# Both heads of a pair in one step of the attention, and a new order of calls

### Which function is being tuned?

```python
def compute_features(z, omega, quad_nodes, quad_weights):      # z: B, 16 heads, T, 8
    zn = z / norm(z)
    proj = einsum('bhtd,rhdm->rbhtm', zn, omega)                # 2 nodes x 32 features
    poly = proj ** 2 * inv_sqrt_m
    prf = exp(clip(proj * sqrt_2s - s, -20.0, 20.0)) * inv_sqrt_m
    return poly * prf * sqrt(quad_weights)                      # B, H, T, 64

def attention_a(x, ...):
    q, k, v = split(x @ w_qkv.T + b_qkv)
    qf, kf = compute_features(q), compute_features(k)
    # causal linear attention: out[t] = sum_{s<=t} (qf[t].kf[s]) v[s] / sum_{s<=t} qf[t].kf[s]
    ...
    return out @ w_out.T + b_out

x = x + attention_a(layernorm(x), ...)
x = x + ffn(layernorm(x), ...)        # fp4 quantised: down(q(silu(gate(q(x))) * up(q(x))))
x = x + attention_b(layernorm(x), ...)  # selective scan, 256 channels x 16 states, then gelu and glu
x = x + ffn(layernorm(x), ...)
return x                              # x: 16 sequences x 256 tokens x 128 channels, f32
```

### What was edited?

Scores, mask, copy and context are one call for a pair. The semaphores count pairs instead of heads. `scores` issues the large matmul of both heads and then the small one of both; `context` goes over the two blocks k with the heads inside. The mask is one 128x512 operation over two banks, the copy one 128x256. All engines get a new order of calls, from the start of the kernel to its end; below are the parts of the orders that the prediction speaks of.

```diff
-        s_ps = events("a_scores_in_psum", 2 * PAIRS)
-        s_diag_done = events("a_scores_masked", 2 * PAIRS)
-        s_cross_done = events("a_scores_cross", 2 * PAIRS)
-        ctx_ps = events("a_context_in_psum", 2 * PAIRS)
+        s_ps = events("a_scores_in_psum", PAIRS)
+        s_diag_done = events("a_scores_masked", PAIRS)
+        s_cross_done = events("a_scores_cross", PAIRS)
+        ctx_ps = events("a_context_in_psum", PAIRS)
...
-            def cross(b, j, h):
-
-                n, m = PAIRS * b + j, 2 * (PAIRS * b + j) + h
-
-                act.wait_ge(s_ps.sem, m + 1)
-                act.wait_ge(s_diag_done.sem, m + 1)
+            def cross(b, j):
+
+                n = PAIRS * b + j
+                act.wait_ge(s_ps.sem, n + 1)
+                act.wait_ge(s_diag_done.sem, n + 1)
                 if n >= S_BUFFERS:
-                    act.wait_ge(ctx_ps.sem, m + 1 - 2 * S_BUFFERS)
-                act.activation(s_sb[:, n % S_BUFFERS, h, P:SEQ], bank[:, SCORE_BANK + h, P:SEQ],
+                    act.wait_ge(ctx_ps.sem, n + 1 - S_BUFFERS)
+                act.activation(s_sb[:, n % S_BUFFERS, :, P:SEQ],
+                               bank[:, SCORE_BANK:SCORE_BANK + 2, P:SEQ],
                                ACT.Copy).then_inc(s_cross_done.sem, 1)
 
             def copy_context(b):
-                act.wait_ge(ctx_ps.sem, ctx_ps.at(b, 2 * PAIRS))
+                act.wait_ge(ctx_ps.sem, ctx_ps.at(b, PAIRS))
...
             square_qk(0)
+            copy_v(1)
             copy_qk(1)
-            copy_v(1)
-            square_qk(1)
             log_norm(0)
             root_norm(0)
+            square_qk(1)
+            exp_a_log()
             log_norm(1)
-            exp_a_log()
             root_norm(1)
             copy_znt(0)
-            copy_znt(1)
             features_in(0, 0)
             features_in(0, 1)
-            copy_ffn_weights()
+            copy_znt(1)
+            cross(0, 0)
             features_in(0, 2)
             features_in(0, 3)
-            cross(0, 0, 0)
-            cross(0, 0, 1)
+            copy_ffn_weights()
+            cross(0, 1)
...
             decay_in(1, 9)
+            gelu(0)
             decay_in(1, 10)
             decay_in(1, 11)
+            gate_tanh(0)
             decay_in(1, 12)
             decay_in(1, 13)
             decay_in(1, 14)
             decay_in(1, 15)
-            gelu(0)
-            gate_tanh(0)
+            ffn_normalise(0, 1)
             gelu(1)
-            ffn_normalise(0, 1)
+            x_magic(0, 1)
             gate_tanh(1)
-            x_magic(0, 1)
             copy_xqt(0, 1)
...
-                    dve.wait_ge(s_ps.sem, 2 * (n + 1 - SLOT_BUFFERS))
+                    dve.wait_ge(s_ps.sem, n + 1 - SLOT_BUFFERS)
...
-            def mask(b, j, h):
-
-                n, m = PAIRS * b + j, 2 * (PAIRS * b + j) + h
-                dve.wait_ge(s_ps.sem, m + 1)
+            def mask(b, j):
+
+                n = PAIRS * b + j
+                dve.wait_ge(s_ps.sem, n + 1)
                 if n >= S_BUFFERS:
-                    dve.wait_ge(ctx_ps.sem, m + 1 - 2 * S_BUFFERS)
+                    dve.wait_ge(ctx_ps.sem, n + 1 - S_BUFFERS)
                 dve.tensor_tensor(
-                    s_sb[:, n % S_BUFFERS, h].rearrange("p (k t) -> p k t", t=P)[:, 0:3:2],
-                    bank[:, SCORE_BANK + h, 0:SEQ + P].rearrange("p (k t) -> p k t", t=P)[:, 0:3:2],
-                    causal[:].unsqueeze(1).broadcast_to([P, TILES, P]), ALU.mult
+                    s_sb[:, n % S_BUFFERS].rearrange("p h (k t) -> p h k t", t=P)[:, :, 0:3:2],
+                    bank[:, SCORE_BANK:SCORE_BANK + 2, 0:SEQ + P].rearrange(
+                        "p h (k t) -> p h k t", t=P)[:, :, 0:3:2],
+                    causal[:].unsqueeze(1).unsqueeze(1).broadcast_to([P, 2, TILES, P]), ALU.mult
                 ).then_inc(s_diag_done.sem, 1)
...
             sum_squares(0)
-            round_weights(4)
-            sum_squares(1)
-            round_weights(5)
             round_weights(6)
             round_weights(7)
+            sum_squares(1)
+            scale_qk(0)
+            round_weights(8)
             scale_weights()
-            round_weights(8)
-            scale_qk(0)
             scale_qk(1)
             clip(0, 0)
             features(0, 0)
             clip(0, 1)
             features(0, 1)
-            mask(0, 0, 0)
+            mask(0, 0)
...
-            def scores(b, j, h):
-                n, m = PAIRS * b + j, 2 * (PAIRS * b + j) + h
+            def scores(b, j):
+
+                n = PAIRS * b + j
                 if n == 0:
                     pe.wait_ge(v_done.sem, v_done.at(0, TILES))
                 pe.wait_ge(feat_done.sem, n + 1)
                 if n:
 
-                    pe.wait_ge(s_diag_done.sem, m - 1)
-                    pe.wait_ge(s_cross_done.sem, m - 1)
-                f = feat[PH * h:PH * (h + 1), n % SLOT_BUFFERS]
-                pe.matmul(bank[:, SCORE_BANK + h, 0:SEQ], f[:, SEQ:SEQ + P], f[:, 0:SEQ],
-                          start=True, stop=True)
-                pe.matmul(bank[:, SCORE_BANK + h, SEQ:SEQ + P], f[:, SEQ + P:], f[:, P:SEQ],
-                          start=True, stop=True).then_inc(s_ps.sem, 1)
-
-            def context(b, j, h):
-
-                n, m = PAIRS * b + j, 2 * (PAIRS * b + j) + h
+                    pe.wait_ge(s_diag_done.sem, n)
+                    pe.wait_ge(s_cross_done.sem, n)
+                for h in range(2):
+                    f = feat[PH * h:PH * (h + 1), n % SLOT_BUFFERS]
+                    pe.matmul(bank[:, SCORE_BANK + h, 0:SEQ], f[:, SEQ:SEQ + P], f[:, 0:SEQ],
+                              start=True, stop=True)
+                for h in range(2):
+                    f = feat[PH * h:PH * (h + 1), n % SLOT_BUFFERS]
+                    last = pe.matmul(bank[:, SCORE_BANK + h, SEQ:SEQ + P], f[:, SEQ + P:],
+                                     f[:, P:SEQ], start=True, stop=True)
+                last.then_inc(s_ps.sem, 1)
+
+            def context(b, j):
+
+                n = PAIRS * b + j
                 if j == 0:
                     pe.wait_ge(v_done.sem, v_done.at(b, TILES))
                     if b:
                         pe.wait_ge(att_done.sem, att_done.at(b, 0))
-                pe.wait_ge(s_diag_done.sem, m + 1)
-                pe.wait_ge(s_cross_done.sem, m + 1)
-                head = heads_of(j)[h]
-                side, quarter, below = head // 8, head % 8 // 2, head % 2
-                first = CPITCH * head - CROWS * below
+                pe.wait_ge(s_diag_done.sem, n + 1)
+                pe.wait_ge(s_cross_done.sem, n + 1)
                 for k in range(TILES):
-                    columns = vext[:, b, k].rearrange("p h e -> p (h e)")[:, first:first + CTILE]
-                    o = bank[CTILE * quarter:CTILE * (quarter + 1), CONTEXT_BANK,
-                             SEQ * side + P * k:SEQ * (side + 1)]
-                    scored = s_sb[:, n % S_BUFFERS, h]
-                    last = pe.matmul(o, columns, scored[:, 0:SEQ] if k == 0 else scored[:, SEQ:],
-                                     start=(k == 0 and below == 0), stop=(k == 1 and below == 1))
+                    for h in range(2):
+                        head = heads_of(j)[h]
+                        side, quarter, below = head // 8, head % 8 // 2, head % 2
+                        first = CPITCH * head - CROWS * below
+                        columns = vext[:, b, k].rearrange(
+                            "p h e -> p (h e)")[:, first:first + CTILE]
+                        o = bank[CTILE * quarter:CTILE * (quarter + 1), CONTEXT_BANK,
+                                 SEQ * side + P * k:SEQ * (side + 1)]
+                        scored = s_sb[:, n % S_BUFFERS, h]
+                        last = pe.matmul(o, columns,
+                                         scored[:, 0:SEQ] if k == 0 else scored[:, SEQ:],
+                                         start=(k == 0 and below == 0),
+                                         stop=(k == 1 and below == 1))
                 last.then_inc(ctx_ps.sem, 1)
...
             transpose_zn(0)
-            transpose_zn(1)
             project(0, 0)
             project(0, 1)
+            transpose_zn(1)
+            scores(0, 0)
+            project(0, 2)
+            project(0, 3)
             ffn_weights()
-            project(0, 2)
-            scores(0, 0, 0)
-            project(0, 3)
-            scores(0, 0, 1)
+            scores(0, 1)
             project(0, 4)
             project(0, 5)
-            scores(0, 1, 0)
-            scores(0, 1, 1)
+            context(0, 0)
+            scores(0, 2)
             project(0, 6)
-            context(0, 0, 0)
-            scores(0, 2, 0)
-            scores(0, 2, 1)
-            context(0, 0, 1)
-            context(0, 1, 0)
-            context(0, 1, 1)
-            scores(0, 3, 0)
-            context(0, 2, 0)
-            scores(0, 3, 1)
-            scores(0, 4, 0)
```

(258 more changed lines are left out.)

54 lines of the change are left out of this document (22 added, 32 removed).

### Where does the old version spend its time?

One profiled execution on the slowest core, in us unless ns is written; L12 is line 12 of the kernel. 1 busy time (PEld: TensorE's weight loads), 2 busy tenths in 40 slices (PEclk: granted clock), 3 DMA queues, 4 the chain that ended last, 5 costly groups with the idle time before them and its releaser, 6 DMA issues.

```text
span 226.0 us, 2299 instructions; the slowest of 8 cores (222.0 to 226.0 us)
## 1 busy us (share of the span) xinstructions
PE 159.6 (71%) x573; PEld 84.0 (37%) x573; DVE 162.3 (72%) x315; ACT 115.0 (51%) x259; POOL 78.4 (35%) x118
## 2 busy tenths in 40 slices
PE   2670399999999996827634578784867677486545
PEld 0320345565465663615313236321212224243324
DVE  6288545655466686136976989999999996559980
ACT  0669177626766511325685639598435460342230
POOL 3705500001314105050006777175757762220700
PEclk9996569999999996785985596969697999557967
DMA  3850000000000000000059960049800000000001
GB/s 95 202 103 0 0 0 0 3 3 0 0 3 1 0 3 0 0 1 0 1 56 130 323 242 0 0 119 269 352 9 0 1 0 0 0 0 0 1 3 46
DMA packets 7679, 11.12 MB, mean 49 GB/s; under 512 B 2537, under 2 KB 5490, under 8 KB 7666
## 3 DMA queue, kind: packets, MB, share of 16 engines
q1 hardware_dynamic: 7122, 10.71, 18.1%
q10 hardware_dynamic: 544, 0.26, 0.4%
HBM read 10.64 MB, written 0.33 MB: 49 GB/s over the span
## 4 chain that ended last, share of the span: by engine, by line
PE 39%; DVE 27%; issue 10%; ACT 10%; POOL 6%; DMA 5%; DVEq 0%; SPq 0%; POOLq 0%; ACTq 0%
PE bank L1595 7%; PE bank L1630 7%; PE bank L1608 6%; DVE state L1306 5%; DMA c_row<-b_and_c_rows 5%; DVE drive L1295 4%; PE bank L1739 2%; PE bank L1695 2%; PE bank L1610 2%; PE bank L1563 2%; POOL read L548 2%; DVE ffn_qh_scale L1170 1%; DVE ffn_h L1216 1%; PE bank L1668 1%; DVE vext L1033 1%
## 5 line engine op out<-in xcount | busy, mean ns | idle before, releaser
L1739 PE MATMUL bank<-read,ident 128*128 128x512 f32 x64 | 39.5, 733 | 14.0 <-POOL read L548 13.2
L548 POOL TENSOR_TENSOR read<-state,c_row 128x512 f32<-128x512 f32 x32 | 39.9, 1267 | 22.4 <-DVE state L1306 19.5
L850 ACT ACTIVATE bank<-conv,neg_a 128x255 f32<-128x255 f32 x64 | 27.4, 466 | 22.7 <-DVE state L1306 22.5
L1306 DVE TENSOR_TENSOR_SCAN state<-bank,drive 128x512 f32<-128x512 f32 x32 | 37.3, 1203 | 0.0
L1739 PEld LDWEIGHTS bank<-read,ident 128*128 128x128 f32 x64 | 12.1, 218 | 37.1 <-POOL read L548 28.3
L1141 DVE TENSOR_TENSOR s_sb<-bank,causal 128x256 f32<-128x256 f32 x32 | 13.3, 420 | 14.2 <-PE bank L1610 14.2
L1295 DVE TENSOR_TENSOR drive<-bank,b_row 128x512 f32<-128x512 f32 x32 | 20.2, 673 | 2.0 <-DMA b_row<-b_and_c_rows 1.9
L537 POOL TENSOR_SCALAR expf<-expf 128x512 f32<-128x512 f32 x8 | 4.9, 612 | 43.5 <-ACT expf L695 43.5
L1630 PE MATMUL bank<-s_sb,vext 128*32 128x256 f32 (+1 forms) x128 | 18.1, 349 | 1.9 <-ACT s_sb L708 1.9
L1595 PE MATMUL bank<-znt,omega 128*128 128x512 f32 x32 | 18.4, 683 | 0.2 <-ACT sqf L697 0.2
L708 ACT ACTIVATE s_sb<-bank 128x128 f32<-128x128 f32 x32 | 8.6, 277 | 17.4 <-DVE s_sb L1141 14.3
(11 more groups left out here) (192 smaller groups left out, 285.9 us busy)
## 6 DMA issues: line engine op xcount, KB each, us to landing
b_row<-b_and_c_rows SPq DMA_DIRECT2D x8, 512.0 KB, 10.9
c_row<-b_and_c_rows SPq DMA_DIRECT2D x8, 512.0 KB, 11.0
omega<-omega_t_dram SPq DMA_DIRECT2D x1, 512.0 KB, 6.5
xa<-x_dram ACTq DMA_DIRECT2D x2, 128.0 KB, 3.4
out_dram<-x SPq DMA_DIRECT2D x2, 128.0 KB, 1.8
wqkv<-w_qkv_t_dram SPq DMA_DIRECT2D x1, 192.0 KB
b_row<-w_down_dram SPq DMA_DIRECT2D x1, 176.0 KB, 5.6
b_row<-w_gate_dram SPq DMA_DIRECT2D x1, 128.0 KB, 4.8
```

The source lines that it names most:

```text
L548: pool.tensor_tensor(read[:, m % READ_BUFFERS], state[:, m % STATE_BUFFERS], c_row[:, s].unsqueeze(1).broadcast_to([P, DT, SEQ]), ALU.mult ...
L850: last = act.activation(decay(m)[:, c, 1:], dt[:, b, c, 1:], ACT.Exp, scale=neg_a[:, c, s:s + 1])
L1306: dve.tensor_tensor_scan(state[:, m % STATE_BUFFERS].rearrange("p c t -> p (c t)"), bank[:, FIRST_BANK[b] + m % DECAYS], drive[:, m % DRIV ...
L1739: pe.matmul(bank[:, FIRST_BANK[b] + 3], ident[:], read[:, m % READ_BUFFERS].rearrange("p c t -> p (c t)"), start=(s == 0), stop=(s == STAT ...
```

### How fast was the old version?

| | before |
|---|---|
| median of 3 runs | 228.21 us (228.0 to 229.16) |
| the profiled execution | 227.74 us, span of its slowest core 226.0 us |
| spans of the 8 cores | 222.0 to 226.0 us, granted clock 0.834 to 0.845 |
| busy: TensorE / VectorE / ScalarE / GpSimd | 159.6 / 162.3 / 115.0 / 78.4 us |
| chain that ended last: TensorE / VectorE / issue / ScalarE | 39% / 27% / 10% / 10% |
| first `project` on TensorE | starts at 28.06 us |
| last pair's `context` | ends at about 92.5 us |
| TensorE and its clock from 85 to 95 us | 7.66 of 10 us busy, clock 0.66 |
| mean of one mask, 128x256 f32 (L1141) | 420 ns |
| mean of one `make_drive`, same operation at 128x512 (L1295) | 673 ns |
| one ScalarE copy from PSUM, 128x128 (L708); 128x256 (L735) | 277 ns; 0.38 us |
| one ScalarE table load | 1.28 us |

### What did the forecast say?

TensorE was taken to bound the kernel from first projection to last context, VectorE the scan. From 228.2 us, 7 for the attention and 2 for the start were subtracted, with zero for scan and tail: about 219 us, range 213.5 to 224.5.

### What happened to the run time?

The edit saved 2.4% of the run time.

| | before | after |
|---|---|---|
| median | 228.05 us (227.01 to 229.16, 10 runs) | 222.84 us (221.21 to 224.69, 10 runs) |
| profiled execution | 227.74 us, span of its slowest core 226.0 us (core 7) | 222.66 us, 220.0 us (core 0) |
| TensorE busy | 159.6 us | 151.9 us |
| VectorE busy | 162.3 us | 162.8 us |

The ratio is 0.9757, 95% interval 0.9726 to 0.9789: 5.2 to 5.5 us faster. The run of 224.69 us, more than 1.5% above the fastest, is left out of the ratio. The forecast was 219 us with 213.5 to 224.5 as its range: the side and the range held, the size was little more than half.

What follows compares the result with a forecast made beforehand.

Steps and rivals of the forecast that it cites:

- Main cause: Attention: TensorE sets the end, and two heads side by side cost it about what one does (context 0.78 against 0.77 us).
- The attention's term: First projection to last context: pairing saves 6.0 us on scores and 3.5 on contexts, less 2.5, leaving 7 us.
- The 9.5 us: Attention, TensorE: paired scores save 7 times 0.86, or 6.0 us, paired contexts about 4.5 times 0.77, or 3.5 us.
- The 2.5 us taken back: Attention: deducted for pairs whose 2.3 us loop of scores, mask and copy does not hide, and for the stage's ends.
- The start: Before the first projection: scaling sequence 0 before the last weight rounding and projecting before turning sequence 1 gives about 2 us.
- Scan and tail: Scan: VectorE bound, work unchanged; table loads cost about what an earlier first sequence in the tail gives back: zero.
- The price named: Scan: `gelu(0)` among the decays costs table loads of 1.28 us each.
- The way to slower that was named: Scans stalled 3 us by table loads, loops exposed 0.5 us at 16 pairs: 11 us, ending near 230; slower 0.04.

### Why the prediction held its range and missed the size

**Main cause: right, and shown.** The kernel became 5.2 us faster, and most of it, 3.7 us, came in the attention, because the two heads of a pair now stand side by side on TensorE. The prediction said that two heads cost TensorE what one costs if they do, and that TensorE sets the end in the attention. The large scores matmul of one head (x2 in the timeline) takes 0.70 us and that of two (x4) 0.70; a context takes 0.84 us for one and for two. TensorE's time on scores and context fell from 37.4 to 28.8 us. When scores and context alternated head by head at the 12 places where they meet, the work unchanged, the kernel took 235.57 us against 222.25 with the heads adjacent, 228.1 being the kernel before; TensorE's busy time in the stage was 71.6 us against 54.5. With mask, copy, scores and context split again into one call for each head, in the new order, the time stayed (ratio 0.9742 against 0.9757). So the gain of the attention is the neighbourhood on TensorE, and not the wider operations or fewer semaphores.

**The attention's term was mis-sized: 7 us forecast, 3.7 measured** (62.2 to 58.5 us from the first projection to the last context, median of the cores). The forecast was 9.5 us saved by heads side by side, less 2.5 us for a loop of scores, mask and copy that does not hide everywhere.
- The 9.5 us was well sized. Scores and context took 8.6 us less, and 10.0 us less (37.4 to 27.4) on the two cores that kept the full clock when `fold_bias` was put back at its old place.
- Not in the sum: TensorE's other work in this stage grew by 2.0 us, as the new order moved some there. The transposes of sequence 1 (1.06 us) came from the start, where the prediction counted them as time won, and the first `down` of the FFN (0.94 us) from behind the last context. The projections took 0.3 us more.
- The 2.5 us taken back had the right size at the wrong place. In the first sequence the loop hides fully: a pair takes 2.68 us, as forecast (2.7), with no idle gap. The idle time, from 2.12 to 4.66 us, came in the second sequence, where the first sequence's FFN is mixed in: with less to do, TensorE runs into its chain of steps. Taking attention calls ahead of FFN calls in the queues of VectorE and ScalarE made this worse, 7.2 us idle and 225.26 us in total, so that chain has no slack there. That the size agreed is luck.
- After those waits the matmuls ran at the lower clock, and a context with a pair's scores took 2.99 us instead of 1.63. This is within the 8.6. It cost the stage only about 0.7 us, as on the two cores that kept the full clock TensorE waited longer for the FFN instead: 57.8 us against 58.5. In the kernel before only core 7 fell so far, the core that the prediction was read from; its stage took 64.5 us and not 62.2.

Together -8.6 + 2.0 + 0.3 + 2.5 is -3.8, with 3.7 measured.

**The start: 2 us forecast, 1.0 measured (the first projection at 26.9 instead of 27.9 us, medians of the cores), by two large terms of opposite sign.** Turning and projecting sequence 0 first took the way from the first q, k, v matmul to the first projection from 17.4 to 13.2 us; about 1 us of this is the turning of sequence 1, which was only moved. But the prediction did not weigh another line of the same order, `fold_bias` behind three roundings of the FFN weights, the first of which waits for a DMA until about 11 us. All eight cores began with q, k, v 2.6 to 4.4 us later. With that one call moved back the first projection came at 24.3 us, 3.6 earlier than before the change, and the kernel took 219.65 us (0.9618 of the time before, against 0.9757).

**Scan and tail: zero forecast, +0.6 measured.** The sum was near, the reason was not. The price named was table loads of ScalarE. The scan did hold four of them instead of two, but no core shows a wait of VectorE inside the scan. What VectorE lost was overlap, because 14 of the 32 scans were put directly behind their own drives: 1.89 us for such a state instead of 1.71. With the old order from the scan on, this stage fell from 66.3 to 64.4 us and the tail rose from 36.3 to 37.3; in the total, 222.38 us with 0.9719 to 0.9814 as its ratio, this net of 0.9 us is not resolved.

**Not foreseen:** the stretch from `add_attention(1)` to the first drive became 2.0 us shorter (24.1 to 22.1), where the FFN's and the mixer's calls were also put in another order. No run took that apart. Without it the kernel would have taken about 224.8 us, an estimate (222.84 + 2.0), just outside the forecast range: that the range held is partly luck.

The way to slower that was named, table loads and exposed loops for 11 us, did not come. The stages sum to -5.3 us: +3.6, -4.2, -3.7, +0.4, -2.0, +1.6 and -1.0.

### What carries over to other kernels?

Look at the timeline for small matmuls on different partitions that take as long for twice the count (x2 and x4 at 0.70 us): putting two of them next to each other in TensorE's queue is worth the full duration of one, as long as TensorE is the bound; merging the operations around them need not bring anything. A change of order must be read in full, on every queue: one call that moved behind a DMA wait cost 3 us here, beside a whole gain of 5.2. When work leaves one stage, look for the stage it enters: about 1 us counted as won at the start was paid in the attention. And when the bound engine gets shorter, ask what other chain is interleaved with it: TensorE's saving of 6.2 busy us in the attention shortened the stage by 3.7.

### What did the runs show of the hardware?

- Matmuls on 64 partitions (0 to 63 and 64 to 127) and matmuls with 32 columns of weights that write to different groups of 32 partitions run at the same time when adjacent: 0.70 us for the large scores matmul of one head and of two, 0.84 us for one and for two heads' context. The Trainium skill, "TensorEngine Tiling (Array Packing)", Key Properties, says that different tiles can load weights and multiply in parallel; the trace agrees.
- Three heads can run side by side too. In the kernel before (timeline of TensorE, core 7) the contexts of three heads that write to three different groups took 0.86 us (x12), where two heads took 0.84:

```profile
84.27 0.86 PE L1630 MATMUL bank<-s_sb,vext 128*32 128x256 f32 x12
```

  The changed order never puts more than two heads' contexts side by side. What four at a time would bring, no run tried.
- The Trainium skill, "TensorEngine Tiling (Array Packing)", Key Properties, also says that changing the tiling mode drains the engine. With the heads alternating, the shape of the matmuls changes at each step, and scores and context took 0.84 and 0.77 us each from start to start (47.62, 48.46, 49.23 us), as lone ones did before the change. Those too stood between matmuls of another shape, so no run here isolates a drain.
- On VectorE independent neighbours start before the one ahead has ended by the records: three drives of 0.67 us take 1.86, and a drive behind a scan starts 1.14 us after it, for a record of 1.22. With a dependence between them a drive and its scan start 0.75 us apart, for a drive of 0.67. One state after the other takes 1.89 us each, three drives and then three scans 1.71: 0.18 us for a state.
- TensorE's granted clock stood at 1.00, fell to 0.50 (the 1.2 GHz level) after a wait of 1.83 us in the attention, and the same matmuls then took 2.99 us instead of 1.63.
